# Four projection banks, one mixing bank, and side stages ahead of the mixing in each step

## The chip, the cores and the metric

The kernel runs on one core of one Trainium2 chip. A core has the engines TensorE (PE, matmul, with its own weight loads, PEld), VectorE (DVE), ScalarE (ACT), GpSimd (POOL) and SyncE (SP), each with its own instruction stream, which wait for one another through semaphores. The metric is the device time of the whole program in microseconds.

## What is computed

The reference looks up 26 embedding rows of 64 numbers for each of 512 samples, projects, normalises and mixes them, takes all pairwise products of the 33 resulting vectors, and runs a small tower on them. Cut to its core:

```python
x = layer_norm(dense_t @ Wd.T, gd, bd)                             # 512 x 128
y = layer_norm(jnp.einsum('bnd,ed->bne', sparse_t, Ws), gs, bs)    # per sample and feature, 128 wide
y = layer_norm(jnp.einsum('bne,pn->bep', y, Wsi), gsi, bsi)        # 26 features mixed to 32
T = jnp.concatenate([x[:, None, :], jnp.swapaxes(y, 1, 2)], axis=1)  # 33 vectors a sample
Z = jnp.einsum('bnd,bmd->bnm', T, T)
out = layer_norm(Z[:, TRIL_I, TRIL_J] @ Wl.T, gl, bl) * mask       # 528 pairs to 384
h = jnp.concatenate([out, r_dense_t], axis=1)
h = jnp.maximum(h @ W_top1 + b_top1, 0.0)
h = jnp.maximum(h @ W_top2 + b_top2, 0.0)
return h @ W_top3
```

All arithmetic is float32.

## The kernel before

The 512 samples go through in four rounds of 128. A round has 26 tiles of gathered rows (128 rows of 64 numbers each), cut into eight groups of 4, 4, 2, 4, 4, 2, 4 and 2 tiles. So there are 32 groups, and a program of 35 steps; every engine walks the same list of steps, written out by hand, in order. There is no scheduler. The names of the change and of the argument, with lines of the kernel before:

- `turn_gathers(g)` (PE, L360) transposes the gathered rows of group g into PSUM; `copy_gathers` (ACT, L572) copies them to `emb_t`.
- `project(g)` (PE, L371) multiplies by `ws_c` into `ps_u`; `square_u` (ACT, L578, one instruction a tile) and `root_u` (ACT, L586) make the deviation; `invert_u` and `scale_u` (DVE, L791, L799) write `u_norm` and count `u_scaled`.
- `mix_features(g)` (PE, L383) mixes the features of 16 samples into `ps_y`; then come `shift_y` (DVE, L807), `square_y` (ACT, L592), `sum_y` (DVE, L814), `root_y` (ACT, L597), `invert_y` and `scale_y` (DVE, L818, L824), which writes `rows`.
- `pairs(g)` (PE, L397) forms the pairwise products of those 16 samples in `ps_z`; `copy_z` (ACT, L614) copies three or two groups' worth to `z_raw`.

Once a round come what is called the side stages here: `turn_z` and `pack_z` (DVE, L833 to L861) transpose the products 32 by 32 and pack them; `turn_pairs` (PE, L404) and `copy_pairs` (ACT, L623); `interaction_layer` (PE, L411); `stats_l` and `scale_l` (DVE, L865, L874) with `root_l` (ACT, L628) between them; `turn_layer` (PE, L418), a ScalarE `scale_l` (L634); `top1` (PE, L429), `relu1` (ACT), `top2` (PE, L440), `relu2` (ACT). The last round's run after the last step. Tables of step numbers (`TURN_Z`, `TURN_PAIRS`, `LAYER`, `STATS`, `TURN_L`, `TOP1`, `TOP2`) say in which step of the list each stands, counted from the round's first step.

In step s before, PE runs `turn_gathers(s)`, then `project(s - 1)`, `mix_features(s - 2)`, `pairs(s - 3)` and then the side stages (only `turn_pairs` stands ahead of the projection). POOL issues the gathers, one indirect DMA a tile, into one set of 26 tiles; group q of a round is gathered anew once `turn_gathers` of the same group of the round before has read it.

## Time and profile before

| | |
|---|---|
| median of 3 runs | 195.98 us (195.95 to 198.95) |
| the profiled execution | 195.89 us |
| its span in the profile | 194.1 us |
| PE / PEld busy | 154.2 / 119.9 us |
| DVE / ACT / POOL busy | 126.1 / 100.6 / 102.0 us |
| mean granted TensorE clock | 0.851 of full speed |

The span is what the profiler sees of the program; the 1.8 us beside it lie outside. A busy figure is the sum of an engine's instructions over stretches that have different limits, so none of them names the bound by itself.

### The profile page before, as it was taken

What the parts mean: (1) busy time and instruction counts of PE and PEld (TensorE: products, weight loads), DVE (VectorE), ACT (ScalarE), POOL (GpSimd) and SP (SyncE); (2) the same over time, 40 slices, a digit from 0 to 9 for tenths busy, and PEclk for the clock granted to TensorE, in tenths of its full rate; (3) what the DMA queues carried; (4) which work ended last, traced back from release to release, by engine and by line L of the source; (5) the groups of instructions that cost most, each with busy time, mean ns of one, the idle gap of its engine ahead of it and who ended that gap; (6) DMA issues with size and microseconds to landing.
All of it is one profiled execution on the core that took longest, in us unless ns stands there. A gap on an engine that the chain in (4) does not pass through costs nothing.

```text
span 194.1 us, 5540 instructions
## 1 busy us (share of the span) xinstructions
PE 154.2 (79%) x2144; PEld 119.9 (62%) x2144; DVE 126.1 (65%) x294; ACT 100.6 (52%) x416; POOL 102.0 (53%) x108
## 2 busy tenths in 40 slices
PE   0265898998776788995999899866989991598994
PEld 0253787445556677554799767665978651494873
DVE  2632965598897885488877877877897688700300
ACT  3013455466776555367854766857557752303152
POOL 1777777777777777777777777878200000000000
PEclk9995555899996555799669999969999999579999
DMA  4533617411111111111011101111000000000000
GB/s 96 165 88 57 269 30 279 148 31 32 27 30 27 29 23 30 27 32 27 25 25 30 32 21 30 26 25 29 19 3 0 3 0 3 0 0 0 3 0 0
DMA packets 5302, 8.37 MB, mean 43 GB/s; under 512 B 2400, under 2 KB 3100, under 8 KB 5021
## 3 DMA queue, kind: packets, MB, share of 16 engines
q0 software_dynamic: 3328, 3.41, 8.0%
q1 hardware_dynamic: 1949, 4.61, 7.3%
q8 instruction: 17, 0.28, 0.6%
q14 instruction: 8, 0.07, 0.1%
HBM read 8.01 MB, written 0.00 MB: 41 GB/s over the span
## 4 chain that ended last, share of the span: by engine, by line
PE 44%; DVE 20%; issue 13%; ACT 11%; POOL 8%; DMA 3%; SPq 0%; DVEq 0%; ACTq 0%
POOL emb L295 8%; PE ps_y L383 7%; PE ps_p L429 6%; PE ps_u L371 6%; DVE y_var L814 5%; PE ps_z L397 5%; DVE rows L824 4%; PE ps_p L411 4%; ACT u_sq L578 3%; DVE y L807 3%; PE ps_p L440 3%; PE ps_u L360 3%; PE ps_y L411 2%; ACT y_sq L592 2%; DVE y_rstd L818 2%
## 5 line engine op out<-in xcount | busy, mean ns | idle before, releaser
L295 POOL DMA_INDIRECT emb<-tbl,idx x104 | 101.8, 979 | 35.1 <-issue 30.8
L383 PE MATMUL ps_y<-wsi,u_norm 64*128 64x96 f32 (+3 forms) x512 | 39.5, 304 | 0.0
L383 PEld LDWEIGHTS ps_y<-wsi,u_norm 64*128 64x128 f32 x512 | 38.8, 228 | 0.8 <-DVE u_norm L799 0.8
L807 DVE SCALAR_TENSOR_TENSOR y<-ps_y,vec,shift 128x512 f32<-128x512 f32 x32 | 23.9, 747 | 13.3 <-PE ps_y L383 13.1
L578 ACT ACTIVATE u_sq<-ps_u 128x128 f32<-128x128 f32 x104 | 27.8, 291 | 0.1
L572 ACT COPY emb_t<-ps_u 128x256 f32<-128x256 f32 (+1 forms) x32 | 10.7, 333 | 33.0 <-PE ps_u L371 23.2
L360 PE MATMUL ps_u<-identity,emb 128*128 128x128 f32 x52 | 13.8, 334 | 15.6 <-issue 12.0
L592 ACT ACTIVATE y_sq<-y 128x512 f32<-128x512 f32 x32 | 20.0, 624 | 11.6 <-DVE y L807 11.5
L397 PE MATMUL ps_z<-rows 128*32 128x33 f32 x1024 | 16.7, 213 | 11.0 <-DVE rows L824 11.0
L371 PE MATMUL ps_u<-ws_c,emb_t 64*128 64x128 f32 x208 | 24.3, 351 | 0.0
L814 DVE TENSOR_REDUCE y_var<-y_sq 128x16 f32<-128x512 f32 x32 | 21.7, 679 | 2.4 <-ACT y_sq L592 2.4
L578 ACT ACTIVATION_READ_ACCUMULATOR u_sq<-ps_u 128x1 f32 x104 | 22.9, 221 | 0.0
L824 DVE TENSOR_TENSOR rows<-y,y_rstd 128x512 f32<-128x512 f32 x32 | 22.2, 692 | 1.1
L360 PEld LDWEIGHTS ps_u<-identity,emb 128*128 128x128 f32 x52 | 6.7, 160 | 25.7 <-issue 21.5
L397 PEld LDWEIGHTS ps_z<-rows 128*32 128x32 f32 x1024 | 13.0, 124 | 14.8 <-DVE rows L824 13.2
L371 PEld LDWEIGHTS ps_u<-ws_c,emb_t 64*128 64x128 f32 x208 | 17.2, 224 | 7.0 <-issue 6.5
L597 ACT ACTIVATE y_std<-y_var,eps 128x16 f32<-128x16 f32 x32 | 9.9, 308 | 21.8 <-DVE y_var L814 21.8
L799 DVE TENSOR_TENSOR u_norm<-ps_u,u_rstd 128x512 f32<-128x512 f32 (+1 forms) x32 | 18.9, 591 | 1.1
L411 PE MATMUL ps_p<-wl,z_t 128*128 128x512 f32 x30 | 16.6, 673 | 0.0
L818 DVE RECIPROCAL y_rstd<-y_std 128x16 f32<-128x16 f32 x32 | 8.0, 250 | 8.8 <-ACT y_std L597 8.8
L429 PE MATMUL ps_p<-l_t,w_top 128*128 128x128 f32 x72 | 12.4, 317 | 1.3 <-ACT l_t L634 1.3
L429 PEld LDWEIGHTS ps_p<-l_t,w_top 128*128 128x128 f32 x72 | 10.8, 225 | 1.9 <-issue 1.7
(105 smaller groups left out, 168.4 us busy)
## 6 DMA issues: line engine op xcount, KB each, us to landing
emb<-tbl,idx POOLq DMA_INDIRECT x104, 2.4
wl<-wl_chunks SPq DMA_DIRECT2D x1, 1280.0 KB
w_top<-w SPq DMA_DIRECT2D x1, 1280.0 KB, 6.2
dense<-dense_t SPq DMA_DIRECT2D x1, 512.0 KB, 4.4
w_top<-w SPq DMA_DIRECT2D x1, 512.0 KB, 3.6
pick<-picks SPq DMA_DIRECT2D x1, 255.0 KB, 2.6
wsi_raw<-wsi_rows SPq DMA_DIRECT2D x1, 208.0 KB, 2.5
wd<-wd_t SPq DMA_DIRECT2D x1, 128.0 KB, 2.5
```

The source lines that it names most:

```text
L295: pool.indirect_dma_start(emb[:, k, :], None, tbl, bass.IndirectOffsetOnAxis(ap=idx[:, g:g + 1], axis=0),).then_inc(gathered[q], 16)
L360: mm = nc.tensor.transpose(ps_u[:, 0, 2 + i, :], emb[:, k:k + 2, :].rearrange("p k d -> p (k d)"), identity[:, :])
L371: mm = nc.tensor.matmul(ps_u[:, half, i, :], emb_t[rows_of, g % 2, i, :], ws_c[rows_of, :], start=True, stop=True)
L383: mm = nc.tensor.matmul(ps_y[:, g % 2, w, lo:hi], u_norm[rows_of, tile, :], wsi[rows_of, tt, b0:b1, :], start=(n == 0), stop=(n == len(par ...
L397: mm = nc.tensor.matmul(ps_z[32 * quarter:32 * quarter + 32, z_cols(bb)], rows[:, b, 2:P + 2], rows[:, b, 0:P + 1], start=True, stop=True)
L411: mm = nc.tensor.matmul(bank, z_t[:, c, :], wl[:, c, :], start=(c == 0), stop=(c == CHUNKS - 1))
L429: mm = nc.tensor.matmul(ps_p[:, BT * c:BT * (c + 1)], w_top1[:, k, 128 * c:128 * (c + 1)], l_t[:, k, :] if kd < 0 else dense[:, kd, BT * r ...
L578: a = nc.scalar.activation(u_sq[:, g % 2, k, :], ps_u[:, k % 2, k // 2, :], ACT.Square, accum_out=u_var[:, g % 2, k:k + 1])
L592: nc.scalar.activation(y_sq[:, g % 2, :, :], y[:, g % 2, :, :], ACT.Square).then_inc(y_squared, 1)
L807: nc.vector.scalar_tensor_tensor(y[:, g % 2, :, :].rearrange("e (w b) p -> e w (b p)", w=2), y_bank(g), col("gs"), shift[:, :, :].rearrang ...
L814: nc.vector.tensor_reduce(y_var[:, g % 2, :], y_sq[:, g % 2, :, :], AX.X, ALU.add).then_inc(y_summed, 1)
L824: nc.vector.tensor_tensor(rows[:, b0:b0 + BANK_B, 2:P + 2], y[:, g % 2, :, :], y_rstd[:, g % 2, :].unsqueeze(2).broadcast_to([128, BANK_B, ...
```

## The change

PSUM has eight banks here: `ps_u` goes from two banks to four (two for each parity of the group), and `ps_y` from four to two. In step s PE now runs `turn_gathers(s)`, then the side stages (`other_stages(s)`), then `mix_features(s - 1)`, `project(s)` and `pairs(s - 2)`. ScalarE and VectorE follow: they square and scale group s and shift, sum and scale the mixed group s - 1 in step s. The packing of the products is gone: the transposes of `turn_z` write the 8 by 8 squares of the layer's weights directly, in five parts (`Z_ORDER`), and the weight chunks are laid out to match. The side stages stand fewer steps apart: `turn_z` in steps 9 and 10 (from 11 and 12), `turn_pairs` in 10 and 11, the layer in 12 and 13, `stats_l` in 13, `turn_layer` in 14, `top1` in 15 and 16, `relu1` in 16, `top2` in 17, counted from the round's first step. The last round's tail runs in pieces of 128 columns, divided between ScalarE and VectorE, with a semaphore for each piece.

```diff
-MIX = 2
-PAIR = MIX + 1
-TURN_Z = PAIR + GROUPS, PAIR + GROUPS + 1
-TURN_PAIRS = {TURN_Z[1] + 1: (0, 1), TURN_Z[1] + 2: (2, 3), TURN_Z[1] + 3: (4,)}
-LAYER = {at + 1: chunks for at, chunks in TURN_PAIRS.items()}
-STATS = max(LAYER) + 1
+MIX = 1
+PAIR = 2
+Z_ORDER = 3, 2, "sums", 1, 0
+Z_READY = 5, 5, 4, 4, 3
+TURN_Z = {GROUPS + 1: Z_ORDER[:3], GROUPS + 2: Z_ORDER[3:]}
+TURN_PAIRS = {GROUPS + 2: (4,), GROUPS + 3: (0, 1, 2, 3)}
+LAYER = {GROUPS + 4: (4, 2), GROUPS + 5: (3, 0, 1)}
+STATS = GROUPS + 5
 TURN_L = STATS + 1
 TOP1 = {TURN_L + 1: (0, 1), TURN_L + 2: (2, 3)}
-TOP2 = max(TOP1) + 1
-RELU2 = TOP2 + 1
+RELU1 = TURN_L + 2
+TOP2 = RELU1 + 1
...
-        ps_u = ps("ps_u", [128, 2, GT, E])
-        ps_y = ps("ps_y", [128, 2, 2, 512])
+        ps_u = ps("ps_u", [128, 2, 2, GT, E])
+        ps_y = ps("ps_y", [128, 2, 512])
...
             def project(g):
                 pe.wait_ge(emb_copied, g + 1)
-                wait(pe, u_scaled, g)
...
             def mix_features(g):
                 pe.wait_ge(u_scaled, g + 1)
-                wait(pe, y_shifted, g - 1)
+                wait(pe, y_shifted, g)
...
-            def step(s):
-                if live(s):
-                    turn_gathers(s)
-                for r, chunks in due_of(s, TURN_PAIRS):
-                    pe.wait_ge(u_scaled, min(s - 1, STEPS))
-                    turn_pairs(r, chunks, ps_u[:, 1, 2:4, :].rearrange("p a b -> p (a b)"))
-                if live(s - 1):
-                    project(s - 1)
-                if live(s - MIX):
-                    mix_features(s - MIX)
-                if live(s - PAIR):
-                    pairs(s - PAIR)
+            def step(s):
+                turn_gathers(s)
+                other_stages(s)
+                if live(s - MIX):
+                    mix_features(s - MIX)
+                project(s)
+                if live(s - PAIR):
+                    pairs(s - PAIR)
...
             def step(s):
+                if live(s - MIX):
+                    shift_y(s - MIX)
+                if live(s):
+                    invert_u(s)
+                    scale_u(s)
+                if live(s - MIX):
+                    sum_y(s - MIX)
                 if due(s, STATS):
                     stats_l(round_at(s, STATS), ps_p[:, :])
+                for r, parts in due_of(s, TURN_Z):
+                    for part in parts:
+                        turn_z(r, part)
                 if live(s - MIX):
+                    invert_y(s - MIX)
+                    scale_y(s - MIX)
                 if due(s, STATS):
                     scale_l(round_at(s, STATS), ps_p[:, :])
...
             def step(s):
                 if live(s):
                     copy_gathers(s)
                 for r, chunks in due_of(s, TURN_PAIRS):
-                    copy_pairs(r, chunks[0] // 2, chunks, ps_u[:, 1, 2:4, :].rearrange("p a b -> p (a b)"))
+                    copy_pairs(r, 0 if chunks == (4,) else 1, chunks, ps_p[:, :])
+                if live(s):
+                    square_u(s)
+                    root_u(s)
+                if due(s, RELU1) and live(s):
+                    relu1(round_at(s, RELU1))
+                if live(s - MIX):
+                    square_y(s - MIX)
                 if due(s, STATS):
                     root_l(round_at(s, STATS))
+                if due(s, TURN_L):
+                    scale_l(round_at(s, TURN_L), ps_p[:, :])
                 if live(s - PAIR) and (s - PAIR) % BANKS in Z_LAST:
                     copy_z(s - PAIR)
                 if live(s - MIX):
                     root_y(s - MIX)
```

Three places where the order of instructions moves. The first is TensorE around `turn_layer`. Before, in its step 18, it stands last, behind the projection (L371), the mixing (L383) and the pairs (L397):

```order
L360 MATMUL ps_u<-identity,emb 128x128
L371 MATMUL ps_u<-ws_c,emb_t 128x128 x4
L383 MATMUL ps_y<-wsi,u_norm 128x96 x4
L383 MATMUL ps_y<-wsi,u_norm 128x128 x2
L383 MATMUL ps_y<-wsi,u_norm 128x32 x2
L397 MATMUL ps_z<-rows 32x33 x16
L418 MATMUL ps_p<-identity,l_norm 128x128 x3
```

After, in step 14, the same stage (now L430) stands behind the turned gathers (L373) and ahead of the mixing of group 13 (L395), the projection of group 14 (L383 of the new file) and the pairs of group 12 (L409):

```order
L373 MATMUL ps_u<-identity,emb 128x128 x2
L430 MATMUL ps_p<-identity,l_norm 128x128 x3
L395 MATMUL ps_y<-wsi,u_norm 128x64 x2
L395 MATMUL ps_y<-wsi,u_norm 128x128 x2
L395 MATMUL ps_y<-wsi,u_norm 128x96 x2
L395 MATMUL ps_y<-wsi,u_norm 128x64 x2
L383 MATMUL ps_u<-ws_c,emb_t 128x128 x4
L409 MATMUL ps_z<-rows 32x33 x16
```

What moved: the layer's transpose went from the end of its step to the front, ahead of the mixing and the projection.

The second is VectorE where it makes `l_norm`, the input of that transpose. Before, in step 17, the statistics stand first, and `l_norm` ahead of `scale_y`:

```order
L865 BN_STATS stats<-ps_p 128x6
L867 MEMSET carrier 128x1
L868 BN_AGGR mean_var<-stats 128x2
L807 SCALAR_TENSOR_TENSOR y<-ps_y,vec,shift 128x512
L791 RECIPROCAL u_rstd<-u_std 128x4
L799 TENSOR_TENSOR u_norm<-ps_u,u_rstd 128x2x2x128
L814 TENSOR_REDUCE y_var<-y_sq 128x16
L872 RECIPROCAL l_rstd<-l_std 128x1
L874 TENSOR_SCALAR l_norm<-ps_p,mean_var,l_rstd 128x384
L818 RECIPROCAL y_rstd<-y_std 128x16
L824 TENSOR_TENSOR rows<-y,y_rstd 128x16x32
```

After, in step 13, the scaled projection `u_norm` of group 13 is written first, then come the sum, the statistics, the rows of group 12, and `l_norm` last:

```order
L843 TENSOR_TENSOR u_norm<-ps_u,u_rstd 128x256
L858 TENSOR_REDUCE y_var<-y_sq 128x16
L892 BN_STATS stats<-ps_p 128x6
L894 MEMSET carrier 128x1
L895 BN_AGGR mean_var<-stats 128x2
L862 RECIPROCAL y_rstd<-y_std 128x16
L868 TENSOR_TENSOR rows<-y,y_rstd 128x16x32
L899 RECIPROCAL l_rstd<-l_std 128x1
L901 TENSOR_SCALAR l_norm<-ps_p,mean_var,l_rstd 128x384
```

What moved: all of the layer's norm now stands behind `u_norm`, the input of the mixing that the transpose precedes on TensorE.

The third is TensorE at the first `turn_pairs`. Before, in step 15, the last of them (L404) stands ahead of a projection, three steps after the VectorE step that packed its input:

```order
L360 MATMUL ps_u<-identity,emb 128x128
L404 MATMUL ps_u<-identity,z_pack 128x128
L371 MATMUL ps_u<-ws_c,emb_t 128x128 x4
L383 MATMUL ps_y<-wsi,u_norm 128x64 x2
```

After, in steps 10 and 11, one step after the VectorE step that transposes them:

```order
L373 MATMUL ps_u<-identity,emb 128x128
L416 MATMUL ps_p<-identity,z 128x128
L395 MATMUL ps_y<-wsi,u_norm 128x64 x2
L395 MATMUL ps_y<-wsi,u_norm 128x128 x2
L395 MATMUL ps_y<-wsi,u_norm 128x96 x2
L395 MATMUL ps_y<-wsi,u_norm 128x64 x2
L383 MATMUL ps_u<-ws_c,emb_t 128x128 x2
L409 MATMUL ps_z<-rows 32x33 x16
L373 MATMUL ps_u<-identity,emb 128x128 x2
L416 MATMUL ps_p<-identity,z 128x128 x4
```

What moved: the distance between producer and consumer is one step, and the mixing stands behind the consumer.

## Rows read from the trace of the kernel before

**Rows 1.** The page, busy time: us, share of span, instructions; then TensorE's clock in tenths

```profile
PE 154.2 (79%) x2144; PEld 119.9 (62%) x2144; DVE 126.1 (65%) x294; ACT 100.6 (52%) x416; POOL 102.0 (53%) x108
...
PEclk9995555899996555799669999969999999579999
```

**Rows 2.** Timeline of POOL, its last gather: start us, us, engine, line

```profile
136.41 0.95 POOL L295 DMA_INDIRECT emb<-tbl,idx  x1 [0.30 <-issue]
```

**Rows 3.** TensorE's waits: us in total, times, longest us

```profile
PE ps_u L360 <- issue: 12.0, 11, 1.9
PE ps_z L397 <- DVE rows L824: 11.0, 16, 4.1
```

**Rows 4.** Timeline of VectorE: groups 9, 22 and 31 scaled, and a step's order

```profile
58.14 0.69 DVE L799 TENSOR_TENSOR u_norm<-ps_u,u_rstd 128x512 f32<-128x512 f32 x1
...
119.35 0.69 DVE L799 TENSOR_TENSOR u_norm<-ps_u,u_rstd 128x512 f32<-128x512 f32 x1
119.95 0.68 DVE L814 TENSOR_REDUCE y_var<-y_sq 128x16 f32<-128x512 f32 x1
...
121.29 0.69 DVE L824 TENSOR_TENSOR rows<-y,y_rstd 128x512 f32<-128x512 f32 x1
121.90 0.75 DVE L807 SCALAR_TENSOR_TENSOR y<-ps_y,vec,shift 128x512 f32<-128x512 f32 x1
...
158.60 0.42 DVE L799 TENSOR_TENSOR u_norm<-ps_u,u_rstd 128x256 f32<-128x256 f32 x1
```

**Rows 5.** Timeline of ScalarE in the same step, and a `relu1`

```profile
117.61 0.29 ACT L578 ACTIVATE u_sq<-ps_u 128x128 f32<-128x128 f32 x1
...
118.80 0.30 ACT L586 ACTIVATE u_std<-u_var,eps 128x4 f32<-128x4 f32 x1
...
120.66 0.31 ACT L597 ACTIVATE y_std<-y_var,eps 128x16 f32<-128x16 f32 x1 [1.04 <-DVE y_var L814]
121.07 0.37 ACT L572 COPY emb_t<-ps_u 128x256 f32<-128x256 f32 x1
...
144.25 1.16 ACT L642 ACTIVATE h<-ps_p,vec 128x128 f32<-128x128 f32 x4
```

**Rows 6.** Timeline of TensorE: a mixing at half clock; projection, mixing and two layer chunks at full

```profile
69.80 1.86 PE L383 MATMUL ps_y<-wsi,u_norm 64*128 64x32 f32 x16
...
138.37 0.71 PE L371 MATMUL ps_u<-ws_c,emb_t 64*128 64x128 f32 x8
138.92 1.01 PE L383 MATMUL ps_y<-wsi,u_norm 64*128 64x64 f32 x16
...
150.19 1.98 PE L411 MATMUL ps_p<-wl,z_t 128*128 128x512 f32 x4
```

**Rows 7.** The chain that ended last: half of `top1`, then `top2`: start us, us

```profile
135.80 2.43 PE ps_p L429 x20
...
145.81 1.98 PE ps_p L440 x16
```

**Rows 8.** Groups by line and form, `turn_z`: busy us, mean ns of one

```profile
L833 DVE STREAM_TRANSPOSE z<-z_raw 128x512 f32<-128x512 f32 x8 | 8.7, 1090 | 1.2 <-ACT z_raw L614 1.2
```

**Rows 9.** Timeline of VectorE, statistics and norm of the layer, third round

```profile
161.15 0.69 DVE L865 BATCH_NORM_STATS2 stats<-ps_p 128x6 f32<-128x512 f32 x1
161.88 0.18 DVE L868 BATCH_NORM_AGGREGATE mean_var<-stats 128x2 f32<-128x6 f32 x1
...
164.19 0.68 DVE L874 TENSOR_SCALAR l_norm<-ps_p,mean_var,l_rstd 128x384 f32<-128x384 f32 x1
```

**Rows 10.** Timeline of TensorE, the last pairs and the `turn_layer` behind them

```profile
165.81 0.67 PE L397 MATMUL ps_z<-rows 128*32 128x33 f32 x32 [4.07 <-DVE rows L824]
166.41 0.90 PE L418 MATMUL ps_p<-identity,l_norm 128*128 128x128 f32 x3
```

**Rows 11.** Stretches: length, PE, PEld, DVE, ACT, POOL busy, granted clock, DMA share

```profile
90.50:93.90 3.40, 1.76 (x25) 1.55 (x25) 3.29 (x9) 2.06 (x10) 2.49 (x4) 0.97 0.14 34
93.90:97.30 3.40, 3.00 (x46) 2.24 (x47) 2.35 (x5) 3.20 (x14) 2.79 (x3) 0.50 0.12 29
```

**Rows 12.** Timeline of the tail: the last `turn_layer` (TensorE), the last copy (ScalarE)

```profile
184.31 0.55 PE L418 MATMUL ps_y<-identity,l_norm 128*128 128x128 f32 x3
...
192.25 0.26 ACT L711 COPY y_out<-ps_p 1x128 f32<-1x128 f32 x1 [0.69 <-PE ps_p L472]
```

More of the change, by code:

```diff
@@ L227, in due_of @@
             return [(round_at(s, lag), what) for lag, what in table.items() if due(s, lag)]
-        def z_pack_of(c):
-            return next(n for n, chunks in enumerate(Z_PACKS) if c in chunks)
         def z_copy_of(m):
@@ L419, in turn_layer, with late_turn_layer @@
                 mm.then_inc(l_turned, 1)
+            def late_turn_layer():
+                for c in range(USED // 128):
+                    pe.wait_ge(l_scaled, LAST + c + 1)
+                    nc.tensor.transpose(late_bank(c), l_norm[:, 128 * c:128 * (c + 1)], identity[:, :]).then_inc(l_turned, 1)
             def top1(r, chunks):
@@ L519, in _ @@
             project_dense((0, 1))
-            for s in range(STEPS + PAIR):
+            for s in range(STEPS - 1):
                 step(s)
-            top1(LAST - 1, (0, 1, 2, 3))
-            turn_pairs(LAST, (0, 1, 2, 3), ps_y[:, 0, 0, :])
-            turn_pairs(LAST, (4,), ps_y[:, 0, 1, :])
-            for c in range(CHUNKS):
-                pe.wait_ge(zt_copied, len(TURN_PAIRS) * LAST + c // 4 + 1)
-                interaction_layer(LAST, (c,), ps_y[:, 1, 0, :])
-            top2(LAST - 1)
-            late_top1(DENSE_K)
-            turn_layer(LAST, ps_y[:, 0, 0, :])
-            pe.wait_ge(h2_ready, LAST)
+            s = STEPS - 1
+            turn_gathers(s)
+            mix_features(s - 1)
+            project(s)
+            pairs(s - 2)
+            other_stages(s)
+            mix_features(s)
+            pairs(s - 1)
+            other_stages(s + 1)
+            late_top1_dense((0, 1))
+            pairs(s)
+            other_stages(s + 2)
+            for n, chunks in enumerate(LATE_TURNS[:2]):
+                turn_pairs(LAST, chunks, late_turn_bank(n))
+            pe.wait_ge(zt_copied, len(TURN_PAIRS) * LAST + 1)
+            interaction_layer(LAST, LATE_TURNS[0], ps_y[:, 1, :])
+            pe.wait_ge(h2_ready, LAST)
+            turn_pairs(LAST, LATE_TURNS[2], late_turn_bank(2))
+            for n, chunks in enumerate(LATE_TURNS[1:]):
+                pe.wait_ge(zt_copied, len(TURN_PAIRS) * LAST + n + 2)
+                interaction_layer(LAST, chunks, ps_y[:, 1, :])
+            late_top1_dense((2, 3))
             output(0, BT * LAST)
-            late_top1(LAYER_K)
+            pe.wait_ge(out_copied, 1)
+            late_turn_layer()
+            late_top1()
             late_top2()
-            pe.wait_ge(late_h2_ready, 1)
-            pe.wait_ge(out_copied, 1)
+            for c in range(H2 // 128):
+                pe.wait_ge(h2_part[c], 1)
             output(BT * LAST, B)
@@ L913, in _ @@
                 step(s)
[L914 to L918 removed]
+            for part in Z_ORDER:
+                turn_z(LAST, part)
+            stats_l(LAST, ps_y[:, 1, :])
+            late_scale_l(ps_y[:, 1, :])
+            late_place_l(1)
+            late_relu1(1)
+            late_relu1(3)
+            late_relu2(1)
 def stream_rows():
```

270 lines of the change are left out of this document (133 added, 137 removed).

## Prediction

> **What bounds the kernel now.** I read the page first. TensorE is busy 79% of the span, and no engine is full; its clock is at full speed (9) in most slices and at half (5) in several stretches [rows 1]. The last gather is issued at 136.4 us [rows 2]; it ends at 137.4, and everything after about 140 us has its data, and the span runs on for 54 us. So POOL is not the end, the steps lag behind it. TensorE's waits name two reasons [rows 3]: 12.0 us ahead of `turn_gathers`, which waits for `scale_u` of two groups back, and 11.0 us ahead of `pairs`, for `rows`. The timelines then give the loop that paces a step. I measure everything from S(g), the end of `scale_u(g)` on VectorE. S(9) is 58.8 us and S(31) is 159.0 [rows 4]: 22 steps in 100.2 us, 4.55 a step. From S(31) to the end of the span it is another 35.1 us.
>
> **The bare step after.** In before's loop, after S(g) come `turn_gathers`, `project`, squares, root, scale. After the change the loop is another one. ScalarE's list has `root_y(g-1)` right ahead of `copy_gathers(g+1)`, and `root_y(g-1)` needs `sum_y(g-1)`, which VectorE runs after `scale_u(g)`. In before's trace that piece is visible: S(22) = 120.04, the sum ends at 120.63, the root runs at 120.66, and the copy of the next gathers ends at 121.44 [rows 4, 5]: 1.4 us, plus 0.1 until TensorE may project. Mixing alone (1.01, less 0.1 overlap) would be done at 1.05. Then the projection of four tiles 0.71 [rows 6] and 0.1 to ScalarE; first square to start of the root 1.19, root 0.30 (117.61, 118.80) [rows 5]; reciprocal and scaling 0.9. Sum 1.5 + 0.8 + 1.5 + 0.9 = 4.7 us. A group of two tiles has two squares less (0.5), half the projection (0.2), 0.27 less scaling (0.69 against 0.42) [rows 4] and a shorter copy: 3.6. A round has five of the first and three of the second: 34.3 us, 4.3 a step. So the bare loop is hardly shorter than today's 4.55. What the change removes, TensorE's 12.0 us of waits [rows 3], it does remove: the wait for `u_scaled` ahead of the turns is a step older. But `mix_features(g)` now waits for S(g) itself, and the projection stands behind it.
>
> **The side stages.** They stand ahead of `mix(s-1)` and `project(s)`, and TensorE works its list in order. The trace shows that: `l_norm` was there at 164.87 [rows 9], yet `turn_layer` ran at 166.41, behind `pairs`, which had waited 4.07 us for `rows` [rows 10]. So a side stage whose input isn't ready at S(s-1) + 0.1 holds the mixing, the projection and all that hangs on them. TensorE's window for other work, from the end of a projection to S, is 2.5 us (1.5 for two tiles), of which `pairs` and the turns take 0.8. Through one round, steps 10 to 17, full clock:
>
> - Step 10, `turn_pairs(4)` waits for parts 3, 2 and the sums of step 9, which VectorE runs behind `sum_y`. A part is half of a 1.09 us transpose [rows 8], and the parts wait for one another: 0.6 + 0.6 + 0.6 + 0.4 after S(9), ready at S + 2.3. Mixing ends near 3.6, so S(10) - S(9) = 5.75 (bare 3.6). I price a part by its elements; strided writing could make it the whole 1.09, which adds 1 us; the packing copies that go lie in VectorE's slack.
> - Step 11, `turn_pairs(0..3)` waits for two parts more: 6.65 (4.7).
> - Step 12, two layer chunks, 1.98 [rows 6]: absorbed, 4.7. Step 13, three chunks, 3.0, overrun the window by 1: 4.1 (3.6).
> - Step 14, `turn_layer` waits for `l_norm`, last in VectorE's step 13: sum to 0.8; statistics 0.9 (161.15 to 162.06) [rows 9]; two roots on ScalarE 0.6; reciprocal, `scale_y`, reciprocal, `l_norm` 2.0: ready at S(13) + 4.2, turned at 4.6. Mixing ends at 5.6: 8.8 (4.7).
> - Step 15, `top1` half waits for ScalarE's scaling of the layer (1.16, as `relu1` [rows 5]), which stands behind `square_y`: ready at S(14) + 1.0; then 2.43 [rows 7]: 6.55 (3.6).
> - Step 16, the other half exceeds a short window: 5.45 (4.7). Step 17, `top2` (1.98 [rows 7]) waits for `relu1`, ready at S(16) + 0.3: 6.5 (4.7).
>
> The round: 5.75 + 6.65 + 4.7 + 4.1 + 8.8 + 6.55 + 5.45 + 6.5 = 48.5 us, against 34.3 bare and some 36 before. Over 22 steps: two rounds 97.0, then steps 26 to 30 once more, 30.0, and group 31, 3.8, since it is projected ahead of `top1`. Add 1.9 in the first round, where `turn_pairs(4)` also waits for the last scaled weight chunk. Sum 132.7 us where before had 100.2.
>
> **The clock.** In the stretch from 90.5 to 93.9 us TensorE was busy 1.76 of 3.40 us, and in the next one the granted clock was 0.50 (the 1.2 GHz level) [rows 11]. The new steps 10, 11, 14 and 15 hold idle stretches of 2 to 5 us, so half clock will be commoner. A mixing then takes 1.86 instead of 1.01 [rows 6], and projections and side stages grow likewise. Priced at half clock, step 10 adds 0.9, step 11 1.5, step 12 2.5, step 14 1.5 and step 15 2.3 (each its mixing, projection and side stage on the path): 8.7 us a round, 26 in all; none adds 0. I take 18, two thirds, because before's half-clock stretches are mostly one or two slices of 4.9 us and end under dense work [rows 1].
> On this the Trainium skill ("TensorE: Matmul & The Clock Gate", section "Loop structure matters more than you think") says that waits between bursts of matmuls send the clock down; the trace agrees [rows 11]. By it the 26 would stand rather than 18.
>
> **The start.** I keep S(9) at 58.8: the gathers pace the first round in both, one tile in about 1.3 us; one step less of lag against a longer loop. Bounds 55 and 63.
>
> **The tail.** From S(31): `top1` half is in the way, so mixing ends at 1.8; the chain of y (0.75 + 0.64 + 0.68 + 0.31 + 0.25 + 0.69 and hand-overs) 5.3; last pairs and copy 6.4; five parts 9.1; turned, copied, then four layer chunks (the fifth ran before) to 14.1; statistics and roots 15.6; norm in pieces; the output of the first three rounds stands in between, `turn_layer` at 16.9. From its start before needed 9.8 (184.3 to 194.1) [rows 12]; split between two engines I take 8.8. Sum 25.7, against 35.1: 9.4 us gained, mainly because most of the third round's `top1` runs under the last steps.
>
> **Sum.** 58.8 + 132.7 + 18 + 25.7 = 235.2 us of span, and 1.8 outside it (195.89 less 194.1): 237.0. The profiled execution is 0.1 us from the median, so it needs no correction.
>
> **The rivals.**
> *The side stages find cover (faster).* If their inputs were ready when TensorE reaches them, as all were before, each of the eight steps of a round would be bare: S(31) = 58.8 + 95 = 153.8, still behind the last gather, and the end is at 153.8 + 25.7 + 1.8 = 181. The point that decides is `l_norm` at S(13) + 0.1 rather than + 4.2. For it: TensorE's 12.0 us of waits do go. Against it: VectorE's list, where everything of the norm stands behind `u_norm`, and the order on TensorE [rows 9, 10]. Half covered, it comes out near before.
> The Trainium skill ("PSUM — Partial Sum Buffer", section "Engine vs sequencer instructions") states that matmuls start and complete in program order, which speaks against this rival; the trace agrees [rows 10]. Were it otherwise, mixing could pass the waiting transpose and 181 would stand.
> *Full clock (slower, less so).* The waits come as computed but the clock holds as before: 237 - 18 = 219.
> *Half clock everywhere in the steps, strided parts at full price.* 237 + 8 + 3 x 2 = 251.
> *The change doesn't do what it says:* the banks don't help, and the bound is VectorE's own 3 us a step; then a step is still no shorter than today's 4.55, and the time is that of before less the tail's 9: 187. VectorE idles in each new step, so this is weak.
>
> **How the numbers follow.** My forecast (waits as computed, clock partly down, 225 to 245) has 0.55, full clock 0.20, half clock everywhere 0.11, partly covered waits ending within 2% of before 0.04, and faster (cover, or VectorE's bound with the shorter tail) 0.10. The range takes in the first three but for their ends: 208 to 251. Faster by over 2% is 0.10, within 2% 0.04, slower 0.86. About 2% is what a measurement of this kernel can tell from no change.
>
> **What would show it.** Right: TensorE idle about 4 to 5 us ahead of the first `turn_layer` of each round and 2 us ahead of each `turn_pairs`; S(17) - S(9) near 50 to 58; the waits for `u_scaled` ahead of the turns gone; more slices of PEclk at 5; S(31) at 195 to 215, and 24 to 28 from there to the end. Wrong: if `l_norm` is there before TensorE asks, if a bare step of four tiles is well below 4.7 because `root_y` doesn't hold the copy, or if the clock stays up through the waits.

## The result, and the profile after

The changed kernel takes **236.91 us** (median of 4 runs, 235.54 to 241.26) where the kernel before, measured beside it, takes 196.52 (median of 4, 195.95 to 198.95): a ratio of 1.207, 95% interval 1.197 to 1.216. It is slower by a fifth, and the forecast was 237.0. Executions that took over 1.5% longer than the fastest of the same kernel are left out of the ratios (each is taken against the kernel before on the same chip) and of the times in the table of experiments; five profiles, marked * there, are of such executions.

Of the profiled execution (235.54 us, span 233.7) first the page: busy time, and TensorE's clock in tenths, to be read against [rows 1].

```profile
PE 170.3 (73%) x2144; PEld 131.6 (56%) x2144; DVE 127.7 (55%) x292; ACT 97.7 (42%) x406; POOL 102.6 (44%) x108
...
PEclk9999558999556995598755997589755796779999
```

No engine is the bound: every share has fallen. TensorE is busy 16 us longer than before with as many matmul entries (2144), and its clock is at 5 in eleven of 40 slices, where before it was in eight; how much of the 16 us is the clock's is told by the run filled to fit, below. Next, TensorE's waits of the changed kernel: us in total, times, longest.

```profile
PE ps_p L430 <- DVE l_norm L901: 14.2, 3, 4.8
...
PE ps_p L416 <- DVE z L885: 8.2, 2, 4.1
PE ps_y L395 <- DVE u_norm L843: 7.3, 6, 1.9
PE ps_p L416 <- DVE z L887: 7.2, 3, 2.4
...
PE ps_p L447 <- ACT l_t L673: 4.4, 2, 2.2
...
PE ps_p L458 <- ACT h L681: 3.9, 2, 1.9
...
PE ps_p L416 <- DVE wl L829: 3.1, 1, 3.1
```

L430 is `turn_layer`, L416 `turn_pairs`, L447 `top1`, L458 `top2`. The waits of [rows 3] ahead of `turn_gathers` are gone from TensorE's list and those ahead of `pairs` but for one of 0.3 us; 41.0 us of waits ahead of the side stages stand in their place, and 7.3 us ahead of the mixing.

The timeline of VectorE gives S(9), S(17), S(25) and S(31) (start, length; S is the sum), the rows that answer to [rows 4]:

```profile
59.29 0.69 DVE L843 TENSOR_TENSOR u_norm<-ps_u,u_rstd 128x512 f32<-128x512 f32 x1
...
115.00 0.69 DVE L843 TENSOR_TENSOR u_norm<-ps_u,u_rstd 128x512 f32<-128x512 f32 x1
...
169.41 0.69 DVE L843 TENSOR_TENSOR u_norm<-ps_u,u_rstd 128x512 f32<-128x512 f32 x1
...
206.71 0.42 DVE L843 TENSOR_TENSOR u_norm<-ps_u,u_rstd 128x256 f32<-128x256 f32 x1
```

A round takes 55.7 and 54.4 us (59.98 to 115.69 to 170.10), and S(31) is 207.1 where it was 159.0. The costliest step of a round is step 14, where `turn_layer` stands. VectorE's and then TensorE's timeline of that step in the second round (step 22 of the list), S(21) being 139.17:

```profile
138.75 0.42 DVE L843 TENSOR_TENSOR u_norm<-ps_u,u_rstd 128x256 f32<-128x256 f32 x1
...
139.68 0.69 DVE L892 BATCH_NORM_STATS2 stats<-ps_p 128x6 f32<-128x512 f32 x1
...
141.44 0.69 DVE L868 TENSOR_TENSOR rows<-y,y_rstd 128x512 f32<-128x512 f32 x1
...
142.24 0.68 DVE L901 TENSOR_SCALAR l_norm<-ps_p,mean_var,l_rstd 128x384 f32<-128x384 f32 x1
```

```profile
137.83 0.44 PE L373 MATMUL ps_u<-identity,emb 128*128 128x128 f32 x2
142.97 0.90 PE L430 MATMUL ps_p<-identity,l_norm 128*128 128x128 f32 x3 [4.70 <-DVE l_norm L901]
143.81 1.97 PE L395 MATMUL ps_y<-wsi,u_norm 64*128 64x64 f32 x16
145.57 1.17 PE L383 MATMUL ps_u<-ws_c,emb_t 64*128 64x128 f32 x8
```

The mixing at 143.81 had had its `u_norm` since 139.17. It stood behind a transpose that waited for `l_norm`, the last thing in VectorE's step. The three stretches around it (length, PE, PEld, DVE, ACT, POOL busy, granted clock, DMA share, GB/s) show what that does to the clock, as [rows 11] did:

```profile
138.00:142.00 4.00, 0.27 (x2) 0.03 (x1) 2.81 (x9) 1.75 (x7) 2.84 (x3) 1.00 0.11 25
142.00:146.00 4.00, 3.03 (x23) 2.70 (x25) 1.05 (x4) 0.00 (x0) 0.95 (x1) 0.61 0.08 16
146.00:150.00 4.00, 1.78 (x42) 1.22 (x40) 2.04 (x4) 3.18 (x14) 1.68 (x2) 0.50 0.04 8
```

TensorE did next to nothing for 4 us, then its clock went to the 1.2 GHz level, and the mixing that everything waits for took 1.97 us instead of 1.01 [rows 6].

### The profile page after: what moved, and what is told of

It reads as the page before. It is cut to its first block, busy times and chain, and to the rows that moved or that the text cites. A ratio compares the mean times of both kernels' runs of the same rounds, so it can differ in the third digit from the quotient of the medians.

```text
span 233.7 us, 5494 instructions
## 1 busy us (share of the span) xinstructions
PE 170.3 (73%) x2144; PEld 131.6 (56%) x2144; DVE 127.7 (55%) x292; ACT 97.7 (42%) x406; POOL 102.6 (44%) x108
## 4 chain that ended last, share of the span: by engine, by line
PE 57%; DVE 17%; ACT 15%; issue 7%; DMA 2%; SPq 1%; ACTq 0%; DVEq 0%
PE ps_y L395 17%; PE ps_u L383 8%; PE ps_p L447 8%; ACT u_sq L619 7%; PE ps_p L423 6%; DVE y_var L858 4%; DVE z L887 4%; PE ps_p L458 3%; PE ps_z L409 2%; ACT y_sq L633 2%; PE ps_p L416 2%; DMA dense<-dense_t 2%; PE ps_u L373 2%; PE ps_y L423 2%; PE ps_p L321 2%
## 5 line engine op out<-in xcount | busy, mean ns | idle before, releaser
L395 PE MATMUL ps_y<-wsi,u_norm 64*128 64x96 f32 (+3 forms) x512 | 47.2, 340 | 7.3 <-DVE u_norm L843 7.3
L395 PEld LDWEIGHTS ps_y<-wsi,u_norm 64*128 64x128 f32 x512 | 42.2, 246 | 18.1 <-DVE u_norm L843 13.8
L383 PE MATMUL ps_u<-ws_c,emb_t 64*128 64x128 f32 x208 | 25.6, 370 | 2.2 <-ACT emb_t L613 2.0
L835 DVE RECIPROCAL u_rstd<-u_std 128x4 f32<-128x4 f32 (+1 forms) x32 | 5.5, 173 | 37.0 <-ACT u_std L627 36.8
L383 PEld LDWEIGHTS ps_u<-ws_c,emb_t 64*128 64x128 f32 x208 | 19.8, 255 | 3.4 <-ACT emb_t L613 3.1
L619 ACT ACTIVATION_READ_ACCUMULATOR u_sq<-ps_u 128x1 f32 x104 | 21.3, 205 | 0.0
L416 PE MATMUL ps_p<-identity,z 128*128 128x128 f32 x17 | 5.0, 414 | 18.4 <-DVE z L885 8.2
L409 PE MATMUL ps_z<-rows 128*32 128x33 f32 x1024 | 17.4, 218 | 0.5 <-DVE rows L868 0.3
L409 PEld LDWEIGHTS ps_z<-rows 128*32 128x32 f32 x1024 | 13.5, 128 | 6.1 <-issue 2.7
L447 PE MATMUL ps_p<-l_t,w_top 128*128 128x128 f32 x72 | 13.2, 332 | 4.4 <-ACT l_t L673 4.4
L373 PE MATMUL ps_u<-identity,emb 128*128 128x128 f32 x52 | 15.2, 362 | 0.0
L416 PEld LDWEIGHTS ps_p<-identity,z 128*128 128x128 f32 x17 | 3.0, 202 | 20.6 <-ACT h L687 8.8
L447 PEld LDWEIGHTS ps_p<-l_t,w_top 128*128 128x128 f32 x72 | 11.7, 242 | 5.1 <-issue 5.0
L613 ACT COPY emb_t<-ps_u 128x256 f32<-128x256 f32 (+1 forms) x32 | 10.2, 318 | 9.6 <-PE ps_u L373 9.6
(107 smaller groups left out, 191.3 us busy)
```

The source lines that it names most:

```text
L373: mm = nc.tensor.transpose(ps_u[:, g % 2, 0, 2 + i, :], emb[:, k:k + 2, :].rearrange("p k d -> p (k d)"), identity[:, :])
L383: mm = nc.tensor.matmul(ps_u[:, g % 2, half, i, :], emb_t[rows_of, g % 2, i, :], ws_c[rows_of, :], start=True, stop=True)
L395: mm = nc.tensor.matmul(ps_y[:, w, lo:hi], u_norm[rows_of, tile, :], wsi[rows_of, tt, b0:b1, :], start=(n == 0), stop=(n == len(parts) - 1 ...
L409: mm = nc.tensor.matmul(ps_z[32 * quarter:32 * quarter + 32, z_cols(bb)], rows[:, b, 2:P + 2], rows[:, b, 0:P + 1], start=True, stop=True)
L447: mm = nc.tensor.matmul(ps_p[:, BT * c:BT * (c + 1)], w_top1[:, k, 128 * c:128 * (c + 1)], l_t[:, k, :] if kd < 0 else dense[:, kd, BT * r ...
L619: a = nc.scalar.activation(u_sq[:, g % 2, k, :], ps_u[:, g % 2, k % 2, k // 2, :], ACT.Square, accum_out=u_var[:, g % 2, k:k + 1])
```

## The experiments

S(31) and "a round" (S(9) to S(17), S(17) to S(25)) are from each kernel's one profiled execution, the time is a median. The versions ran on several chips and at several times, and the kernel before took 193.8 to 197.7 us beside them. So the difference of two times in this table can be off by some 4 us; the ratios allow for that.

| run | us | ratio to before, 95% | rounds, us | S(31), us |
|---|---|---|---|---|
| the kernel before | 196.0 | 1 | 36.9, 36.8 | 159.0 |
| the changed kernel | 236.9 | 1.207 (1.197 to 1.216) | 55.7, 54.4 | 207.1 |
| side stages last | 217.0 | 1.122 (1.107 to 1.137) | 46.4, 46.6 | 189.5 |
| only `turn_layer` last | 222.8 | 1.156 (1.131 to 1.181) | 50.4, 49.9 | 194.2 |
| last, and copy ahead of `root_y` | 218.4 | 1.133 (1.115 to 1.150) | 47.2, 47.8 | 189.0 |
| waits overfilled * | 240.1 | 1.248 (1.227 to 1.270) | 57.8, 54.4 | 214.1 |
| waits filled to fit | 217.3 | 1.111 (1.096 to 1.127) | 48.1, 46.6 | 188.8 |
| mixing two behind | 222.9 | 1.135 (1.123 to 1.146) | 46.5, 47.8 | 189.5 |
| the same, consumers later * | 221.2 | 1.126 (1.111 to 1.142) | 47.0, 51.2 | 191.7 |
| every handover a step back * | 191.3 | 0.971 (0.963 to 0.979) | 40.8, 41.3 | 168.0 |
| the same, once more | 192.0 | 0.972 (0.962 to 0.982) | 40.9, 38.0 | 162.0 |
| the same, orders changed * | 196.4 | 0.998 (0.993 to 1.003) | 42.1, 40.3 | 168.4 |
| every handover back, filled | 187.0 | 0.948 (0.940 to 0.955) | 37.7, 36.7 | 158.8 |
| the kernel before, filled * | 190.2 | 0.975 (0.966 to 0.984) | 32.1, 36.3 | 154.2 |

**Side stages last.** All side stages move behind `pairs`, in the same step.

```diff
 def step(s):
     turn_gathers(s)
-    other_stages(s)
     ...
     if live(s - PAIR):
         pairs(s - PAIR)
+    other_stages(s)
```

> The changed kernel with one edit: TensorE runs the side stages at the end of each step, behind mixing, projection and pairs, instead of ahead of the mixing. Banks, lags and all else as changed. Theory A (a side stage whose input is late holds the mixing and the projection): the long waits ahead of mixing go, a round falls from 54.4 to about 40 us, and the time to about 198 us (190 to 208). Rival B (the new loop itself is long: one mixing bank, mixing behind its own scaling): the waits only change their name and the time stays above 225 us. Rival C (half of it was lost to the clock alone): 215 to 225.

217.0 us: 17 to 20 us come back (17 by the ratios, 20 by the times). By the number alone this is rival C's (215 to 225), but the mean granted clock was 0.794 as against 0.796 in the changed kernel, so the clock isn't what came back. The waits of TensorE there:

```profile
PE ps_y L395 <- DVE u_norm L843: 20.5, 14, 2.8
...
PE ps_u L383 <- ACT emb_t L613: 6.8, 9, 1.8
...
PE ps_p L430 <- DVE l_norm L901: 1.0, 3, 0.3
```

The wait for `l_norm` fell from 14.2 to 1.0 us. But 20.5 us now stand ahead of the mixing: it needs the scaling of the step just before, and with the side stages out of the way nothing covers that. The place of the side stages is 40 to 50% of the loss, not all of it: theory A had the cause right and expected twice the effect.

**Only `turn_layer` last.** The same edit for one step of eight.

```diff
 def step(s):
     turn_gathers(s)
-    other_stages(s)
+    if not due(s, TURN_L):
+        other_stages(s)
     ...
+    if due(s, TURN_L):
+        other_stages(s)
```

> The changed kernel with only turn_layer moved to the end of its step (three instances); the other side stages stay ahead of the mixing. Theory A: three waits of 4.8 us ahead of it go from the path, of which 4.1 each were the term of the sum: 237 - 12 = 225 us, down to 219 if the clock stays up too. Rival B (the loop is the bound, the stages only sit in its idle time): 235 or more.

222.8 us, 10 to 14 less for three instances (10 by the ratios, 14 by the times). Up to S(31) it is 13.0 (207.1 less 194.2), 4.3 each: the prediction's 8.8 less 4.7 for this step, 4.1, and a little clock. Step 14 took 5.4 to 5.5 us instead of 10.0. One wait in one step of eight is a quarter to a third of the whole loss.

**Copy ahead of `root_y`.** The prediction held that `root_y` holds the copy of the next gathers and so the bare step. On top of the first run:

```diff
     if live(s):
         copy_gathers(s)
+    if live(s) and live(s - 1 - MIX):
+        root_y(s - 1 - MIX)
     ...
-    if live(s - MIX):
+    if not live(s + 1) and live(s - MIX):
         root_y(s - MIX)
```

> As the kernel with the side stages last, and on ScalarE the copy of the next gathers runs ahead of the root of the mixed group behind, not after it. The term tested is the bare step: 4.7 us with the root in the loop, 4.3 without. Theory A: 0.3 to 0.4 us in most of some 25 steps, 6 to 10 us less than the kernel without this edit. Rival (mixing or TensorE's own work paces the step, the copy is always early): within 2 us of it.

218.4 us, no gain, as the rival had it. That piece alone didn't hold the step. What it freed came back as a wait of `pairs` for rows:

```profile
PE ps_z L409 <- DVE rows L870: 12.7, 19, 1.6
```

**The waits filled, too full.** To price the clock alone, TensorE multiplies finished data into the mixing bank while it would wait; the results are never read. 6, 5, 9, 5 and 4 matmuls of 512 columns in the five waiting steps of a round.

```diff
+FILL = {GROUPS + 2: 6, GROUPS + 3: 5, TURN_L: 9, TURN_L + 1: 5, RELU1 + 1: 4}
...
+def fill(s, n):
+    wait(pe, y_shifted, s - MIX)
+    for _ in range(n):
+        nc.tensor.matmul(ps_y[:, 0, :], identity[:, :], wl[:, 0, :], start=True, stop=True)
```

> The changed kernel with matmuls of 512 columns, whose results are overwritten unread, put into the waits ahead of the side stages: 6 and 5 ahead of turn_pairs, 9 ahead of turn_layer, 5 ahead of top1, 4 ahead of top2. They are sized to end about when the wait ends at full clock. It tests the clock term of the sum, 18 us. If that is right the granted clock stays at its upper level in the steps and the time falls to 219 to 225 us. If the clock costs little, the time stays within 3 us of 237; if the filling runs past the waits, it is longer.

240.1 us, and no answer. The timeline of step 14 in the second round shows why: nine of them took 8 us where the wait was 4.7.

```profile
143.28 7.97 PE L522 MATMUL ps_y<-wl,identity 128*128 128x512 f32 x18
151.09 0.49 PE L431 MATMUL ps_p<-identity,l_norm 128*128 128x128 f32 x3
```

One such matmul of float32 stands in the trace as two and takes 0.89 us (7.97 by 9). The clock was all but full from the first round's step 10 on, but the filling itself now held the steps.

**The waits filled to fit.** The same with 4, 3, 5, 2 and 2.

> The changed kernel with matmuls on finished data (into the mixing bank, results never read) ahead of the side stages in the five waiting steps, this time fewer than the waits are long (4, 3, 5, 2 and 2 of 512 columns; an earlier run with 6, 5, 9, 5 and 4 overran the waits). The waits stay, TensorE is merely kept at work in them, so only the granted clock should move. If the lowered clock costs the 18 us that the prediction gave it: about 219 us, a round near 48.5 us. If most of that price belongs to other engines' work (the steps are held by chains through VectorE and ScalarE, which the clock does not touch): 230 to 237 us, a round of 52 to 55 us. Clock in the steps near 0.95 in both cases; where it isn't, nothing is told.

**217.3 us**, the first of the two answers. Page and timeline of the same step as above:

```profile
PEclk9999999999799999999999999999999999799999
```

```profile
129.30 4.54 PE L522 MATMUL ps_y<-wl,identity 128*128 128x512 f32 x10
134.17 0.55 PE L431 MATMUL ps_p<-identity,l_norm 128*128 128x128 f32 x3 [0.32 <-DVE l_norm L910]
134.64 1.11 PE L396 MATMUL ps_y<-wsi,u_norm 64*128 64x64 f32 x16
135.59 0.67 PE L384 MATMUL ps_u<-ws_c,emb_t 64*128 64x128 f32 x8
```

`turn_layer` still waits for `l_norm` to the same point, but what follows runs at 2.4 GHz: the mixing in 1.11 instead of 1.97. TensorE has 44 idle matmuls more (x2232 entries on the page where there were x2144, two for each), and the kernel is 19 to 20 us faster (18.8 by the ratios, 19.6 by the times, 20.2 by the steps). That is the clock term of the prediction, taken alone. Without the 39 us of filling (44 x 0.89) TensorE was busy 149 us here, so the longer busy time of the changed kernel, 170.3, is the clock's.

**Mixing two behind.** This builds on the run with the copy ahead of `root_y`. With the side stages last, the mixing waited for the scaling of the step before. So the mixing goes back to two groups behind; the tables of the side stages move a step with it.

```diff
-MIX = 1
-PAIR = 2
+MIX = 2
+PAIR = 3
...
-TURN_Z = {GROUPS + 1: Z_ORDER[:3], GROUPS + 2: Z_ORDER[3:]}
-TURN_PAIRS = {GROUPS + 2: (4,), GROUPS + 3: (0, 1, 2, 3)}
+TURN_Z = {GROUPS + 2: Z_ORDER[:3], GROUPS + 3: Z_ORDER[3:]}
+TURN_PAIRS = {GROUPS + 3: (4,), GROUPS + 4: (0, 1, 2, 3)}
```

> Four projection banks, one mixing bank, direct squares and the tail in pieces all stay; each step mixes the group two behind (as before the change), forms pairs of the group three behind, has the side stages last on TensorE and root_y behind the next copy_gathers on ScalarE; the side stages' tables move one step later with it. Theory A (mixing on the loop of scaling is what held the steps of the two runs with the stages last): no S-to-mixing edge is left, a step is held by sum, root, squares, root, scaling, 3.6 us, or by TensorE's work, about 4.2: S(31) near 64 + 22 x 4.3 = 158 and 185 to 190 us in all. Theory B (ScalarE's order holds the steps: copy_pairs ahead of the squares and relu1 ahead of square_y wait for side stages that now stand last on TensorE): S(31) near 170 and about 200 us. That the four banks bring nothing at all (rival): no better than 196.

222.9 us; both theories expected a far shorter time, so neither is shown by it. The number would fit the rival (no better than 196), which names no cause for the other 27 us and which this run doesn't test. Timeline of TensorE and ScalarE, around step 20:

```profile
117.58 0.71 PE L383 MATMUL ps_u<-ws_c,emb_t 64*128 64x128 f32 x8 [1.25 <-ACT emb_t L616]
...
120.40 0.67 PE L409 MATMUL ps_z<-rows 128*32 128x33 f32 x32 [2.11 <-DVE rows L873]
121.00 1.12 PE L416 MATMUL ps_p<-identity,z 128*128 128x128 f32 x4
...
122.15 0.58 ACT L665 COPY z_t<-ps_p 128x512 f32<-128x512 f32 x1 [3.54 <-PE ps_p L416]
...
122.63 0.28 ACT L622 ACTIVATE u_sq<-ps_u 128x128 f32<-128x128 f32 x1
```

The projection was done at 118.3, and its squares began at 122.6: ScalarE's `copy_pairs` stands ahead of them and waits for `turn_pairs`, which is behind `pairs`, which waits for `rows`. Of the two causes that were named, the second acted here, but it isn't all, as the next run shows.

**Consumers later.** ScalarE takes `copy_pairs`, the layer's scaling and `relu1` behind the squares, the last two a step later than TensorE's part.

```diff
-    for r, chunks in due_of(s, TURN_PAIRS):
-        copy_pairs(...)
     square_u(s); root_u(s)
     ...
     square_y(s - MIX)
+    if due(s, TURN_L + 1):
+        scale_l(round_at(s, TURN_L + 1), ps_p[:, :])
+    if due(s, RELU1):
+        relu1(round_at(s, RELU1))
     copy_z(s - PAIR)
+    copy_pairs(...)
```

> As the run before it (mixing two behind, side stages last), with ScalarE's side work moved too: copy_pairs, the layer's scaling and relu1 stand behind the squares and roots of the step, the last two a step later than the TensorE work that they read, and all five layer chunks run in one step. Theory A (nothing of the side stages is waited for in the loop any more, TensorE's own work or the gathers pace a step): S(31) 148 to 156, about 180 us, faster than the kernel before. Theory B (the loop through sum, root, squares was the bound already in the run before it): no more than 3 us below that run.

221.2 us: 1.7 less than the run before it, which is within theory B's 3, though the rows show another cause than the one it names. Timeline of TensorE and ScalarE, end of step 16 and head of step 17:

```profile
95.67 1.62 PE L447 MATMUL ps_p<-l_t,w_top 128*128 128x128 f32 x6 [2.62 <-ACT l_t L676]
...
100.52 0.37 ACT L616 COPY emb_t<-ps_u 128x256 f32<-128x256 f32 x1 [4.62 <-PE ps_u L373]
```

What waits behind a side stage is now the next `turn_gathers`: `top1` waited 2.6 us for ScalarE, ran 4.4, and only then was the next group turned, copied and projected, one after another, in the same step. A side stage at the end of a step is at the head of the next. In the changed kernel, and in these runs, turning, copying and projecting a group all stand in one step. The kernel before has a step between them.

**Every handover a step back.** The four projection banks, the one mixing bank, the direct squares and the tail stay; the order is that of the kernel before, but for the place of the turns.

```diff
 def step(s):
-    turn_gathers(s)
-    mix_features(s - MIX)
-    project(s)
+    project(s - 1)
+    mix_features(s - MIX)
+    turn_gathers(s)
     pairs(s - PAIR)
     other_stages(s)
```

with the squares and the scaling of group s - 1 on ScalarE and VectorE.

> The four projection banks, the one mixing bank, the direct squares and the tail in pieces stay; every handover of the loop gets a step back. TensorE's step: project the group behind, mix the group two behind, turn the newest, pairs of three behind, side stages last; ScalarE squares the group behind before it copies the new gathers, and takes the layer's scaling and relu1 a step after the TensorE work that they read. Theory A (the two runs with mixing two behind stayed slow because turning, copying and projecting a group still followed one another inside one step, behind side stages that wait): now no work of TensorE waits for another engine's work of the same step, a step costs TensorE's own 4.2 to 4.5 us, S(31) at 152 to 160, and 182 to 190 us in all, faster than the kernel before. Theory B (the pieces themselves are slow: four banks, direct squares, or half clock whatever the order): 200 us or more. Tail from S(31) 27 to 30 us.

**0.971 of the kernel before** (191.3 us), and 0.972 when run again on another chip (192.0). So the 41 us that the change cost all come back with the order of the steps (handovers, side stages, ScalarE's list) while the banks, the direct squares and the tail stay as changed. It stays just above the 182 to 190 us that were expected, and S(31) at 168.0 and 162.0 above the 152 to 160. Its waits and stretches, from the second of its two runs:

```profile
PE ps_z L409 <- DVE rows L856: 11.7, 13, 1.9
```

```profile
116.00:120.00 4.00, 2.03 (x42) 1.34 (x40) 3.29 (x10) 2.13 (x13) 3.09 (x4) 0.75 0.13 24
120.00:124.00 4.00, 4.00 (x56) 3.33 (x56) 3.40 (x7) 3.19 (x12) 3.09 (x4) 0.50 0.12 21
```

A wait of 1.9 us ahead of `pairs` falls into the first of the two, and the granted clock of the second is 0.50, the 1.2 GHz level. In the 8 us before that wait TensorE was busy 7.9, with a granted clock of 1.00.

**Orders changed.** VectorE forms `rows` ahead of the statistics and the transposes; on ScalarE `root_y` goes ahead of `root_l`, and `relu2` to the head of the step.

> The run before it (every handover a step back) with two orders changed. VectorE forms rows (invert_y, scale_y) ahead of the layer statistics and of the parts of turn_z, and ScalarE's root_y stands ahead of root_l; relu2 stands at the head of ScalarE's step instead of behind copy_z. In that run TensorE waited 1.84 us for rows behind the statistics step and 1.4 us for relu2 in each of two rounds, was busy about 2.1 of 4 us there, and ran the next 4 to 20 us at the 1.2 GHz level. Theory A (each lowered stretch hangs on one such wait, so removing 2 waits of 1.4 to 1.8 us a round gives back them and the clock behind them): 3 to 6 us a round less, 180 to 188 us. Theory B (the clock falls anyway, and only the waits themselves come off): 2 to 3 us less a round at most, 189 to 195 us by the median.

0.998 (0.993 to 1.003): both theories missed, and by the ratios it lost the 3% again. The medians of all executions, 196.7 us and 197.4 for the run before it, show no such loss, so no more is settled than that it gained nothing. The waits went on to others:

```profile
PE ps_p L430 <- DVE l_norm L889: 4.8, 3, 1.6
PE ps_z L409 <- DVE rows L856: 4.0, 6, 0.9
...
PE ps_p L416 <- DVE z L873: 2.5, 3, 1.0
```

VectorE has the same work in that step in either order, and TensorE now waits for what stands last in it. The edits were not run one by one.

**The same, filled, and once more bare.** 25 matmuls of 256 columns go where the trace of that kernel showed a wait ahead of a lowered stretch.

```diff
+FILL_AHEAD = {6: 3, 7: 2, 15: 4, 19: 2, 23: 4, 27: 2, 31: 4}
+FILL_BEHIND = {19: 2, 27: 2}
...
+def fill(s, n):
+    for _ in range(n):
+        nc.tensor.matmul(ps_u[:, s % 2, 1, 2:4, :], identity[:, :], dense[:, 0, 0:256], start=True, stop=True)
```

The expectation on record says 26; the two tables add up to 25, and the page has 50 entries more than that of the bare kernel.

> The kernel of e8_all_lags_back with 26 matmuls on finished data (256 columns each, into an unused part of the projection banks, results never read) where its trace showed TensorE waiting ahead of a stretch at the 1.2 GHz level: 3 and 2 in steps 6 and 7, 4 ahead of pairs in steps 15, 23 and 31, 2 ahead and 2 behind pairs in steps 19 and 27. Each takes about 0.43 us at full clock, so four fit the wait of 1.84 us. Theory A (the lowered stretches of that kernel, about 45 of the 152 us up to S(31), hang on these waits): clock 0.95 and above, S(31) at 150 to 158, 178 to 186 us. Theory B (they hang on the whole step's share of work, or VectorE and ScalarE pace the steps at full clock anyway): within 2% of that kernel, 190 to 197 us.

> The kernel of e8_all_lags_back once more, unchanged, on the chip that the filled one runs on, so that the two can be compared directly. 191 to 198 us, 0.96 to 0.99 of the kernel before.

**187.0 us, 0.948 (0.940 to 0.955)**, the fastest kernel of this study; the bare one on the same chip 192.0, so the filling is worth 5.0 us, 2.6%. The clock of the bare one, then of the filled one:

```profile
PEclk9996855999995569958999999589999997599999
```

```profile
PEclk9999957999955569999999999999999999999999
```

From the sixteenth of the 40 slices on it holds. The lowered stretch before that, slices 12 to 15, 51 to 69 us, is still there. TensorE was busy for 4.3 to 5.0 of every 5 us in it, and the clock stayed down; five of them:

```profile
55.00:60.00 5.00, 5.00 (x64) 3.90 (x60) 4.05 (x10) 3.30 (x15) 3.78 (x5) 0.50 0.14 27
```

The time moved as theory A said, with a mean clock of 0.935 for the 0.95, S(31) = 158.8 for 150 to 158, and a total just above the 178 to 186.

**The kernel before, filled.** Is that lead the filling alone?

```diff
+FILL = {9: 1, 11: 1, 12: 1, 13: 1, 14: 1, 18: 2, 26: 2, 27: 1}
...
 def step(s):
+    fill(s, FILL.get(s, 0))
     if live(s):
         turn_gathers(s)
```

> The kernel before the change, with ten matmuls on finished data (512 columns, into the mixing bank that is free, results never read) ahead of turn_gathers in steps 9, 11 to 14, 18, 26 (two each in the last two) and 27, where its trace shows 0.7 to 1.9 us of waiting. It tells how much of the filled version's lead is filling alone. Theory A (before's lowered stretches, 60 to 80, 92 to 102 and near 129 us, cost it about 8 us): 186 to 190 us, the same as the filled version with the four banks, whose banks then bring nothing. Theory B (a step of before is held by its own loop through scale_u at either clock): 193 to 196 us, and the lead of the filled version belongs to the banks and the tail.

190.2 us, 0.975 (0.966 to 0.984): ten idle matmuls make the kernel before 2.5% faster. All 4.8 us that S(31) gained, it gained in the first round (32.1 for 36.9), where the clock of the kernel before was at 0.50 from 60 to 78 us [rows 1]. The last scaling of each of the two filled kernels, the one with four banks first:

```profile
158.40 0.43 DVE L841 TENSOR_TENSOR u_norm<-ps_u,u_rstd 128x256 f32<-128x256 f32 x1
```

```profile
153.81 0.42 DVE L807 TENSOR_TENSOR u_norm<-ps_u,u_rstd 128x256 f32<-128x256 f32 x1
```

S(31) of the old kernel with two banks is the earlier one, 154.2 against 158.8. But its first round ran at full clock and that of the four-bank kernel at half up to 69 us (32.1 against 37.7). In the second round, with the granted clock at 0.95 and 1.00, they took 36.3 and 36.7, from S(25) to S(31) 26.5 and 27.1. From S(31) to the end of the span the old kernel needs 36.0 us (190.2 less 154.2), the other 25.8 (184.6 less 158.8). So in this pair of single executions, on two chips, the tail is worth 10.2 us, of which the steps take 4.6 back; the steps with four banks (and direct squares and other tables beside them) are no faster. Neither theory had it so: the total came out as A's upper end, the split as B's second half. By these rows the steps of the filled old kernel with the new tail would come to about 154.2 + 25.8 + 1.8 = 182 us. That is an estimate; it wasn't run.

## Why the prediction was right, point by point

**The mechanism** was the one named: side stages ahead of the mixing hold it until their input is there. `turn_layer` waits 4.8, 4.7 and 4.7 us (14.2 in three), `turn_pairs` up to 4.1 and 2.4, and moving `turn_layer` alone gave 13.0 us back up to S(31). Of the signs, the 2 us ahead of each `turn_pairs` was too short for the one of step 10: the prediction's own figures, a window of 2.5 us less 0.8 of work, and then 2.3 more, make 4.0. The rival of cover (181) stood on `l_norm` at S(13) + 0.1; it came at S(21) + 3.75 in the second round (142.92 less 139.17), where the prediction had 4.2.

**The steps at full clock** can be read off the run filled to fit, second round, S(17) to S(25):

| step of the round | 10 | 11 | 12 | 13 | 14 | 15 | 16 | 17 | sum |
|---|---|---|---|---|---|---|---|---|---|
| predicted, full clock | 5.75 | 6.65 | 4.7 | 4.1 | 8.8 | 6.55 | 5.45 | 6.5 | 48.5 |
| filled to fit | 5.6 | 6.6 | 4.6 | 3.7 | 8.3 | 6.2 | 5.3 | 6.3 | 46.6 |
| the changed kernel | 6.8 | 8.4 | 4.6 | 3.7 | 10.0 | 7.7 | 5.3 | 7.8 | 54.4 |

The 22 steps took 127.0 us filled, where the sum had 132.7: 5.7 too much, 2.9 of it in steps 13 to 17 of the two full rounds, each 0.1 to 0.5 too dear, and 1.5 in the steps from 26 on. In the changed kernel they took 147.15.

**The clock** was put at 18 us, between 0 and 26. It cost 18.8 by the ratios, 19.6 by the times, 20.2 by the steps (147.15 less 127.0). That the 18 came so near was luck in part. The 26 are three full rounds of 8.7, but 22 steps hold two and the steps 10 to 14: 23.8 by the same prices. And the reason for taking two thirds misreads [rows 1]: before's stretches at 5 are four, three and one slices long, not mostly one or two. The cost sat in steps 10, 11, 14, 15 and 17 with 1.2 to 1.8 us each. Step 12, priced at 2.5, cost nothing, as its clock was back by then; step 17, not priced, cost 1.6. The Trainium skill ("TensorE: Matmul & The Clock Gate", section "Loop structure matters more than you think") had the right sign: waits ahead of the matmuls sent the clock down, though its own example is a wait for DMA, and here TensorE waited for VectorE and ScalarE. The 26 that the prediction drew from it would have been too much.

**The bare step**, 4.7 us for four tiles through `root_y` and the copy, was 0.3 too dear: step 12 took 4.4 to 4.6. The prediction had the mixing done at S + 1.05 and the copy at S + 1.4, and so took the chain through `root_y` as the one that holds. In step 12 of the first round of the filled kernel, S(11) being 75.51, both end at 76.70, S + 1.2:

```profile
75.56 1.14 PE L396 MATMUL ps_y<-wsi,u_norm 64*128 64x32 f32 x16
...
76.35 0.35 ACT L622 COPY emb_t<-ps_u 128x256 f32<-128x256 f32 x1
```

So moving `root_y` alone gave nothing. From there it is projection 0.7, squares 1.2, root 0.3, reciprocal and scaling 0.9 and their handovers, 4.4 in all.

**Parts of `turn_z`** were priced at 0.6 each, with 1.09 possible. The group of the changed kernel, to be read against [rows 8], and the small transpose of the kernel before:

```profile
L887 DVE STREAM_TRANSPOSE z<-z_raw 128x256 f32<-128x256 f32 x16 | 10.1, 632 | 1.3 <-ACT z_raw L656 1.1
```

```profile
L836 DVE STREAM_TRANSPOSE z_sums<-z_raw 128x32 f32<-128x32 f32 x4 | 0.8, 191 | 0.0
```

Half the elements, 0.63 us. On the line through before's two sizes (0.19 for 32 columns, 1.09 for 512) a dense one of 256 would take 0.61, an estimate: writing in 8-element pieces cost next to nothing.

**The start**: S(9) 60.0 for 58.8. **The tail**: from S(31) 26.6 us (233.7 less 207.1) for 25.7, where before needed 35.1; it was 25.8 to 28.2 in the other versions with this tail, but for the two with mixing two behind and all else in one step (32.3 and 34.4). The sum had 235.2 and the span is 233.7: steps 5.7 too dear, clock 2.2, start 1.2 and tail 0.9 too cheap, and these cancel in part. A forecast of 237.0 for 236.9 is closer than its terms were.

**The other rivals.** Full clock, 219, is what filling gave, 217.3, but not what happened by itself. Half clock throughout, 251, did not come about. VectorE as the bound (187) is out: with every handover back, the same work of VectorE fits into 168 us and less up to S(31), against 207.

Still open: how the remaining 20 us of the changed kernel without its side stages in the way split between ScalarE's order and the handovers. They came back together, in one run, and were not separated. Nor does any run have the changed order with two projection banks, so what the four banks do by themselves is not measured.
